# Block maxima of the attention scores from copies of 32 rows, with TensorE making the two neighbouring copied slots together

### Which function is being tuned?

```python
def reference(x, ...):
    xn = _layernorm(x, axis=-1)
    x = x + attn(xn, ...) + ffn(xn, ...)

def attn(x, Wq, bq, Wk, bk, Wv, bv, Wo, bo, attn_scale):
    q = (x @ Wq.T + bq).reshape(B, T, H, D)
    k = (x @ Wk.T + bk).reshape(B, T, H, D)
    v = (x @ Wv.T + bv).reshape(B, T, H, D)
    scores = jnp.einsum('bqhd,bkhd->bhqk', q, k) * attn_scale[0]
    mask = _chunk_mask(T, CHUNK)          # blocks of 64; later keys are masked
    scores = jnp.where(mask[None, None], -jnp.inf, scores)
    attn = jax.nn.softmax(scores, axis=-1)
    out = jnp.einsum('bhqk,bkhd->bqhd', attn, v).reshape(B, T, C)
    return out @ Wo.T + bo

def ffn(x, Wr, W1, b1, W2, b2, fw1, fb1, fw2, fb2):
    scores, experts = jax.lax.top_k(jax.nn.softmax(xf @ Wr), TOP_K)
    y_fb = gelu(xf @ fw1 + fb1) @ fw2 + fb2
    for e in range(N_EXPERTS):
        # ranks among the eligible tokens; the first CAP are kept
        idx = jnp.nonzero(keep, size=CAP, fill_value=0)[0]
        h = gelu(xf[idx] @ W1[e] + b1[e])
        y = y.at[idx].add((h @ W2[e] + b2[e]) * (w_e[idx] * valid)[:, None])
    # tokens over the capacity take y_fb instead
```

### Which lines change?

The maxima stage no longer reads the 72-row layout. It has copies of its own, mq and mk, of 32 rows for each head: two parts of q against two of k, four groups of heads side by side on the 128 partitions. Of the 20 slots of a batch 14 (before: 10) are copied by ScalarE and 6 (before: 10) reduced by VectorE; the slots go in the order copied, copied, reduced. TensorE makes the two copied neighbours together: the products of both, then the masks of both, with one mask matmul for each bank. Three slots of PSUM go round. The batches run in natural order, the full 72-row operands of the first two attention batches are loaded later in the stage, the experts' stores move from GpSimd's to SyncE's queue, and the loops of the stage are unrolled. In the attention the heads are paired differently, v has a narrower layout whose frame GpSimd sets at the start of the stage, and its sum is written in two operations. q's blocks in memory are 6 for a batch instead of 5.

```diff
-QBLOCKS = 2 * NPARTS - 1
+QBLOCKS = 2 * NPARTS
+MLOADS = 16
...
+
+        def load_m(sp, n):
+
+            for hq in range(G):
+                heads = slice(G * hq, G * (hq + 1))
+                for a in range(2):
+                    rows, slot = slice(32 * hq + 16 * a, 32 * hq + 16 * (a + 1)), n % 2
+                    q0, k0 = (n * QBLOCKS + 1 - a) * P, n * NPARTS * P
+                    sp.dma_start(mq[rows, slot, :, :].rearrange("r g t -> r (g t)"),
+                                 qp_d[q0:q0 + 2 * P, :].rearrange("(r h) t -> r h t", h=H)[:, heads, :]
+                                 .rearrange("r g t -> r (g t)")).then_inc(b_ld[slot], 16)
+                    sp.dma_start(mk[rows, slot, :, :].rearrange("r g t -> r (g t)"),
+                                 kp_d[k0:k0 + 2 * P, :].rearrange("(r h) t -> r h t", h=H)[:, heads, :]
+                                 .rearrange("r g t -> r (g t)")).then_inc(b_ld[slot], 16)
...
+                                                                (kp_d, NPARTS, 1, 0, 0, NPARTS), (qp_d, QBLOCKS, 0, 4, 0, 2)):
                             sp.dma_start(d[bass.ds((n * blocks + first) * P, some * P), :].rearrange("(j p) t -> p j t", p=P),
-                                         parts[:, k, m, 0:some, :]).then_inc(s_st[k], 16)
+                                         parts[:, k, m, part:part + some, :]).then_inc(s_st[k], 16)
                 for k in range(2):
-                    sp.wait_ge(s_st[k], 48 * (B // 2) + 1)
+                    sp.wait_ge(s_st[k], 64 + 1)
+                    load_m(sp, k)
+                for k in range(2):
+                    sp.wait_ge(s_st[k], 64 * (B // 2) + 1)
                     sp.wait_ge(s_xst[k], 16 * (B // 2) + 1)
                 for j in range(2):
...
 
         NS = H * 10 // 8
-        HS = NS // 4
+        NY = 14
+        NX = NS - NY
+        HY = NY // 2
+        RS = 3
+        NCP = 3
         TS = 17
         EX0 = (0, 10)
...
+        ORDER = [s for j in range(NX) for s in (2 * j, 2 * j + 1, NY + j)] + list(range(2 * NX, NY))
+        AT = {s: t for t, s in enumerate(ORDER)}
+
+        def slot_blocks(s):
+            out = []
+            if s < 8:
+                for b in range(2):
+                    out.append((b, 2 * (s % 2) + b, s // 2, 0, 0, 4, 0))
+            elif s < 16:
+                for qt, at in ((1, 0), (3, 3)):
+                    for b in range(2):
+                        out.append((b, 2 * (s % 2) + b, (s - 8) // 2, qt, qt, 4 - qt, at))
+            else:
+                for j in range(2):
+                    for b in range(2):
+                        out.append((b, 2 * (s % 2) + b, 2 * ((s - 16) // 2) + j, 2, 2, 2, 2 * j))
+            return out
+
+        def diagonals(s):
+            return slice(0, 1) if s < 8 else slice(0, 4, 3) if s < 16 else slice(0, 4, 2)
+
+        def slot_bank(n, t):
+            return 2 * ((n * NS + t) % RS)
 
         cm = ExitStack()
...
+                def next_m(p):
+
+                    sp.wait_ge(b_s, (p - 1) * NS)
+                    load_m(sp, p)
...
-
-                sp.wait_ge(b_st[1], 16 * (B // 2) + 1)
-                load_shifts(sp, 0, 0)
+                sp.wait_ge(s_sc, 16 * TOPK * NT)
+                expert_rows(0)
+                expert_rows(1)
+                for e in range(2, E):
+                    sp.wait_ge(s_y2, e - 1)
+                    expert_weights(e)
+                    expert_rows(e)
...
-                dve.sem_inc(b_m, 2)
-                dve.sem_inc(b_q, 1)
-                dve.sem_inc(b_h, 1)
-                dve.sem_inc(b_sh, 1)
-                dve.sem_inc(s_y2c, 1)
-
-                def odd_maxima(n, k, h, step):
-
-                    dve.wait_ge(b_q, 3 * (2 * n + h) + step + 4)
+                def reduce_slot(n, t):
...
+                def halve(n, y):
+
+                    dve.wait_ge(b_cp, n * NY + y + 1)
+                    if n >= 1 and y % HY == 0:
+                        dve.wait_ge(b_q, 3 * (2 * (n - 1) + y // HY) + 1)
+                    dve.tensor_tensor(half[:, y // HY, y % HY, :, :], cp[:, (n * NY + y) % NCP, :, 0:P // 2],
+                                      cp[:, (n * NY + y) % NCP, :, P // 2:], ALU.max).then_inc(b_h, 1)
+
+                def fold(n, h, step):
+
+                    done = 3 * (2 * n + h) + step
+                    if done:
+                        dve.wait_ge(b_q, done)
                     if step == 0:
-                        dve.wait_ge(b_h, 2 * HS * n + HS * (h + 1) + 2)
+                        dve.wait_ge(b_h, n * NY + (h + 1) * HY)
                         dve.tensor_tensor(quarter[:, :, :, :], half[:, h, :, :, 0:P // 4], half[:, h, :, :, P // 4:],
                                           ALU.max).then_inc(b_q, 1)
                     elif step == 1:
                         dve.tensor_tensor(eighth[:, :, :, :], quarter[:, :, :, 0:P // 8], quarter[:, :, :, P // 8:],
                                           ALU.max).then_inc(b_q, 1)
                     else:
-                        odd = blkmax[:, k, :].rearrange("p (t o b) -> p t o b", o=2, b=8)[:, HS * h:HS * (h + 1), 1, :]
-                        dve.tensor_reduce(odd, eighth[:, :, :, :], AX.X, ALU.max).then_inc(b_q, 1)
...
-                        if s in extra:
-                            extra[s]()
-
-                def expert_out(e, j):
-                    dve.wait_ge(s_y2, e + 3)
-
-                    dve.wait_ge(s_yst, e + 1)
+                def maxima(n, extra):
+                    if n:
+                        finish(n - 1, -1)
+                    for t in range(NS):
+                        if t % 3 == 2:
+                            j = t // 3
+                            reduce_slot(n, t)
+                            halve(n, 2 * j)
+                            halve(n, 2 * j + 1)
+                            if n:
...
+                def copy_slot(n, t):
+                    y = n * NY + ORDER[t]
+                    act.wait_ge(b_s, n * NS + t + 1)
+                    if y >= NCP:
+                        act.wait_ge(b_h, y - NCP + 1)
+                    bank = slot_bank(n, t)
+                    act.activation(cp[:, y % NCP, :, :],
+                                   pm[:, bank:bank + 2, :].rearrange("p a (b c) -> p (a b) c", c=P), ACT.Copy).then_inc(b_cp, 1)
 
                 def gelu(e, j, c):
...
-                def scores(n, k, s):
-
-                    pe.wait_ge(b_cp if s % 2 else b_m, n * (NS // 2) + s // 2 + 1)
-                    fresh = set()
-                    for h, qt, kt, m, at in slot_pieces(s):
-                        bank, c0 = slot_bank(s) + at // 4, (at % 4) * P
-                        pe.matmul(pm[:, bank, c0:c0 + m * P], qT[0:QROWS, k, h, qt * P:(qt + 1) * P],
-                                  kT[0:QROWS, k, h, kt * P:(kt + m) * P],
-                                  start=bank not in fresh, stop=False, skip_group_check=True)
-                        fresh.add(bank)
-                    for h, qt, kt, m, at in slot_pieces(s):
-                        bank, c0 = slot_bank(s) + at // 4, (at % 4) * P
-                        if kt == qt:
-                            mm = pe.matmul(pm[:, bank, c0:c0 + P], ident_bf[:, :], hide[:, :],
-                                           start=False, stop=True, skip_group_check=True)
+                def slot_free(n, t):
+                    g = n * NS + t
+                    if g >= RS:
+                        m, u = divmod(g - RS, NS)
+                        s = ORDER[u]
+                        if s < NY:
+                            pe.wait_ge(b_cp, m * NY + s + 1)
+                        else:
+                            pe.wait_ge(b_m, m * NX + s - NY + 1)
+
+                def products(n, t):
+                    s, bank, fresh = ORDER[t], slot_bank(n, t), set()
+                    for b, hq, hg, qt, kt, m, at in slot_blocks(s):
+                        rows = slice(32 * hq, 32 * (hq + 1))
+                        pe.matmul(pm[:, bank + b, at * P:(at + m) * P], mq[rows, n % 2, hg, qt * P:(qt + 1) * P],
+                                  mk[rows, n % 2, hg, kt * P:(kt + m) * P],
+                                  start=b not in fresh, stop=False, skip_group_check=True)
+                        fresh.add(b)
+
+                def masks(n, t):
+                    s, bank = ORDER[t], slot_bank(n, t)
+                    for b in range(2):
+                        d = pm[:, bank + b, :].rearrange("p (n c) -> p n c", c=P)[:, diagonals(s), :]
+                        mm = pe.matmul(d, ident_bf[:, :], hide[:, :].unsqueeze(1).to_broadcast([P, 1 if s < 8 else 2, P]),
+                                       start=False, stop=True, skip_group_check=True)
                     mm.then_inc(b_s, 1)
 
+                def scores(n, t):
+
+                    together = {0: (t, t + 1), 1: (), 2: (t,)}[t % 3]
+                    for u in together:
+                        slot_free(n, u)
```

(123 more changed lines are left out.)

305 lines of the change are left out of this document (132 added, 173 removed).

### Where does the old version spend its time?

How to read it: one execution, slowest core, us unless ns; L and a number is a source line. 1 busy time by engine, 2 the same in 40 slices (tenths; PEclk the granted TensorE clock), 3 DMA queues, 4 the chain that set the end, 5 groups by cost and what they waited for, 6 DMA issues and landing times. The chain is left out here.

```text
span 544.8 us, 11481 instructions
## 1 busy us (share of the span) xinstructions
PE 454.3 (83%) x3735; PEld 277.0 (51%) x3735; DVE 396.6 (73%) x804; ACT 318.8 (59%) x380; POOL 248.0 (46%) x260
## 2 busy tenths in 40 slices
PE   1789970579999933998999964999998999999994
PEld 0466640447867722776677752244444434443442
DVE  7988864599999950996788880557767776677774
ACT  1377740145565621555365643588886888888780
POOL 7521201006777778771100103762717274756571
PEclk9899995569999975999799995599999999999997
DMA  7545558713765605738476110037374654747101
GB/s 203 204 168 193 193 186 182 159 35 89 194 132 114 139 3 146 152 93 195 96 171 138 60 26 20 25 81 153 86 143 102 120 124 91 169 93 152 36 1 39
DMA packets 39614, 64.12 MB, mean 118 GB/s; under 512 B 7915, under 2 KB 32445, under 8 KB 37549
## 3 DMA queue, kind: packets, MB, share of 16 engines
q1 hardware_dynamic: 33548, 59.48, 45.3%
q0 software_dynamic: 4736, 3.93, 3.0%
q10 hardware_dynamic: 1296, 0.30, 0.3%
HBM read 49.77 MB, written 19.69 MB: 127 GB/s over the span
## 5 line engine op out<-in xcount | busy, mean ns | idle before, releaser
L1350 ACT ACTIVATE pb<-ps 128x1024 f32<-128x1024 f32 x160 | 155.4, 1024 | 35.3 <-PE ps L1468 35.3
L1382 DVE TENSOR_TENSOR pb<-pb,keep_min 128x512 f32<-128x512 f32 (+1 forms) x160 | 106.7, 678 | 68.0 <-ACT pb L1350 67.7
L1014 ACT ACTIVATE cp<-pm 128x1024 bf16<-128x1024 f32 x80 | 81.9, 1024 | 91.0 <-PE pm L1081 87.3
L889 DVE TENSOR_REDUCE blkmax<-pm 128x8 f32<-128x1024 f32 x80 | 97.5, 1218 | 44.7 <-PE pm L1081 43.9
L1074 PE MATMUL pm<-kT,qT 72*128 72x128 bf16 (+3 forms) x704 | 102.9, 275 | 22.3 <-DMA kT<-kp_d 20.1
L1468 PE MATMUL ps<-qT,kT 74*128 74x384 bf16 (+3 forms) x512 | 98.5, 314 | 7.8 <-ACTq L1340 7.2
L1486 PE MATMUL po<-pb,v_s 128*32 128x512 f32 (+3 forms) x1024 | 91.4, 454 | 0.7 <-DVE pb L1382 0.7
L786 POOL DMA_INDIRECT xg_d<-xn_all,idx x64 | 63.8, 997 | 53.4 <-DVEq L966 34.2
L1074 PEld LDWEIGHTS pm<-kT,qT 72*128 72x128 bf16 x704 | 60.0, 101 | 53.8 <-issue 39.1
L1316 POOL DMA_INDIRECT g<-y_d,idx_s x64 | 70.7, 1105 | 24.2 <-issue 17.1
L1468 PEld LDWEIGHTS ps<-qT,kT 74*128 74x128 bf16 x512 | 38.5, 100 | 83.4 <-ACT pb L1350 48.9
(11 more groups left out here) (147 smaller groups left out, 593.1 us busy)
## 6 DMA issues: line engine op xcount, KB each, us to landing
qT<-qp_d SPq DMA_DIRECT2D x42, 384.0 KB
kT<-kp_d SPq DMA_DIRECT2D x42, 384.0 KB
w_s<-in_L_ffn_W_dram SPq DMA_DIRECT2D x16, 256.0 KB, 3.1
qp_d<-parts SPq DMA_DIRECT2D x8, 384.0 KB, 2.6
kp_d<-parts SPq DMA_DIRECT2D x8, 384.0 KB, 3.2
xT<-xnT_d SPq DMA_DIRECT2D x12, 256.0 KB, 10.5
x_all<-in_L_attn_x_dram SPq DMA_DIRECT2D x4, 512.0 KB, 4.7
xnT_d<-xnT SPq DMA_DIRECT2D x8, 256.0 KB, 3.2
```

Source lines behind the costliest of these rows:

```text
L889: dve.tensor_reduce(blkmax[:, k, s * 8:s * 8 + 8], pm[:, slot_bank(s):slot_bank(s) + 2, :].rearrange("p a (b c) -> p (a b) c", c=P), AX.X, ...
L1014: act.activation(cp[:, (s // 2) % 2, :, :], pm[:, 4:6, :].rearrange("p a (b c) -> p (a b) c", c=P), ACT.Copy).then_inc(b_cp, 1)
L1350: act.activation(pb[:, r, :], ps[:, s:s + 2, :].rearrange("p a c -> p (a c)"), ACT.Exp).then_inc(a_e, 1)
L1382: dve.tensor_tensor(v, v, m, ALU.min).then_inc(a_m, 1)
```

### What were the times without the change?

| | before |
|---|---|
| median time | 549.18 us (547.45 to 549.46, 3 runs) |
| profiled execution: time, span | 546.39 us, 544.8 us |
| TensorE busy | 454.3 us (83%), mean granted clock 0.907 |
| TensorE weight loads | 277.0 us (51%) |
| VectorE busy | 396.6 us (73%) |
| ScalarE busy | 318.8 us (59%) |
| GpSimd busy | 248.0 us (46%) |
| DMA | 64.12 MB, mean 118 GB/s |

### Did it help?

New time over old: 0.946, so faster.

| | before | after |
|---|---|---|
| median time | 548.44 us (547.45 to 549.46, 4 runs) | 519.49 us (518.2 to 529.23, 4 runs) |
| ratio to before, 95% interval | | 0.946, [0.943, 0.950] |
| profiled span | 544.8 us | 517.4 us |
| TensorE busy, mean granted clock | 454.3 us, 0.907 | 424.2 us, 0.915 |
| VectorE busy | 396.6 us | 377.1 us |

The times in the table are of all runs; ratios, and the medians of the experiments, leave out runs more than 1.5% above the fastest of the same kernel (here that of 529.23 us).

A forecast was written before the change was run, and what follows sets the result against it. TensorE was taken as busy throughout the expert half's second half. From 549.2 us, 7 (stage start), 5 (scatter sooner), 10 (expert half) and 4 (attention's wait) were subtracted, giving 523 us, range 506 to 539.

The forecast's parts named there:

- the overlap: Expert half: with 32 rows, four row groups may run side by side; TensorE could fall to about 21 us a batch.
- the pair's wait for two free buffers: Expert half: pairs made only when both buffers are free leave gaps in ScalarE's copies; estimate 24.5 us a batch.
- The start of the stage: Maxima stage: compact copies need only stores long done, so it begins near 92 instead of 99.5, 7 us earlier.
- The first expert: End of the scatter: experts start at 201 instead of 213.6, from the earlier stage start and quicker routing, 12 us in all.
- a quicker routing: Maxima stage: VectorE has fewer reductions, folds and halvings between routing steps, so the scatter comes 5 us sooner in the stage.
- The expert half: Last four batches of the maxima stage: 24.5 us a batch instead of about 27, a gain of 10 us.
- the gap ahead of attention: Before attention: in the new batch order the first shifts are long stored, so attention need not wait for them; 4 us.
- Attention: Last part of the kernel: stays as it is, with a few memsets ahead of it; no gain counted.
- The strongest way to a slower kernel: Expert half: no row-group overlap, the pair's serial chain and a 1.2 GHz clock give 34 us a batch, about 561 us; slower 0.05.

### Why was the prediction right, and where it missed?

The forecast was 523 us against 549, the measured medians are 519.5 against 548.4. The sum held, in part by luck: up to the first expert 7.3 us were gained where 12 were forecast, and attention, which was to stay as it is, gave 5.0 us that are not firmly the change's.

**The main cause is that matmuls on different groups of 32 rows run side by side in TensorE.** In the kernel before, TensorE was busy for all of the 54.6 us from 267.0 to 321.6, the second half of the expert half (the last four batches of the maxima stage), so its work there set the time. With the heads assigned so that the eight products of a pair of copied slots fall on one row group, and nothing else changed in columns or instructions, those products took 0.98 us instead of 0.34, a batch of the expert half 27.5 us instead of 24.4 (27.3 in the kernel before), and the kernel 552.0 us, 1.013 of the time before [1.007, 1.019]: all of the 29 us are gone. Fewer matmuls (512 products instead of 704, 320 masks instead of 512) and the shift of slots from VectorE to ScalarE (112 copied instead of 80) are in that kernel too and did not make it faster than before. I had called the overlap plausible because attention's matmuls on 32 columns overlap; for rows it was a guess then, and is shown now. The Trainium skill, in "TensorE: Matmul & The Clock Gate", Part 3 on packing small matmuls by row and column tiling, says that matmuls whose operands start at different multiples of 32 partitions run concurrently. The trace agrees: eight matmuls take 0.34 us on four groups and 0.98 on one, a factor of 2.9.

**Making two slots together.** The prediction named the pair's wait for two free buffers as a cost and took 24.5 us a batch; 24.4 was measured. Made slot by slot, so that two row groups run at a time instead of four, a batch took 25.7 us: the pairing itself is worth 5.1 us in the expert half. That kernel's runs took 526.9 to 538.4 us; the profiled one, 533.7 us, also holds a first expert 3.7 us later and a clock that stayed low for 20 us at the start of attention instead of 5, which the pairing is not shown to cause.

**The start of the stage (forecast 7 us, measured 4.2): the term that was too large.** I had let the data set the start, near 92 us. It was SyncE: it issues 32 small loads at 0.46 us each before the barrier between the stages, the last at 93.3 us, and TensorE waits for that barrier until 95.3. With the 16 loads of the second batch issued behind the barrier the stage started at 88.7 us and the kernel took 515.9 us.

**The first expert (forecast 12 us earlier, measured 7.3).** The 5 us forecast from a quicker routing came (the first scatter 19.5 us into the stage instead of 25.1; which of the savings on VectorE gave them was not tested). Beside the late start, 2.6 us were lost behind it: the scatter took 83.8 us from first to last instead of 82.1, and the first expert came 7.7 us after the last scatter instead of 6.9. I had not looked at what moving attention's operands does: 4.6 MB are now loaded from 150 us on, ahead of the small copies for the fifth batch, issued at 164 and landed at 197. TensorE waited 10.1 us for them. With those operands loaded in the expert half this wait was gone, but the same bytes then delayed the later experts' rows, and the kernel took 530.9 us. How much of the 2.6 us they cost stays open: in three profiles with the operands ahead of the copies (the changed kernel twice, and a kernel that loads attention's shifts last) the first expert started at 203.7, 206.3 and 212.1 us, with them behind at 203.3. The experts' rows are asked for when the scatters' completion is signalled. That was 4.1 and 9.6 us after the end of the last scatter instruction where the DMA engines were 93 and 95% busy from 197 to 200 us, and 1.1 us after it where they were 37 and 41% busy, once with the operands ahead and once behind. The Trainium skill, in "DMA: Bandwidth & Descriptors", section on queues, rings and completion order, says that the write that signals a DMA's end lands only after every earlier write of that DMA engine, across its queues. The four traces agree with it.

**The expert half (forecast 10 us, measured 11.4) and the gap ahead of attention (forecast 4, measured 3.8)** came as said.

**Attention (forecast unchanged, measured 5.0 us shorter): the term that was missing.** Its work is the same (ScalarE busy for 160.6 us before, 160.4 after); the granted clock after the gap was 0.50 for 20 us before, and low for only 5 us after, which makes the first attention batch 23.7 us instead of 29.2. I had counted the gap and not the clock behind it. How firmly this gain belongs to the change stays open. With gaps of 11.4 and 12.0 us ahead of attention the clock was low for long both times, but with gaps of about 8 us it was low for 5 us in three profiles and for longer in three, up to 27 us, so the length of the gap alone does not decide. With the shifts loaded last, which brought the 11.4 us gap back, the median was 522.0 us, ratio 0.945 to the kernel before, where the changed kernel has 0.946.

**The strongest way to a slower kernel**, no overlap, was priced at 561 us, and the kernel with the products on one row group took 552.0. Its sign was right and its place was wrong: I had put the loss in the expert half, at 34 us a batch and a clock of 1.2 GHz. There a batch took 27.5 us, and the clock was 1.00 from the second batch on. More was lost in the fallback half (the first four batches), which at a clock of 0.68 to 0.72 no longer fitted behind the scatter and, with the loads that SyncE issues behind it, moved the first expert from 206.3 to 225.3 us.

### What carries over to other kernels?

Where TensorE is the limit and the contraction is short, lay the operands out so that matmuls that follow each other start at different groups of 32 partitions, and issue as many of them together as there are groups: 0.34 us against 0.98 for eight here. Each group wrote to a PSUM bank of its own in these kernels; no run tried it otherwise. Then count what the layout costs elsewhere: many small DMAs ahead of a barrier are paid on the issuing queue (32 times 0.46 us; with 16 of them behind the barrier the stage started 6.6 us sooner), and a large prefetch delayed the small transfers behind it in both places tried: the next batch's copies in one, the experts' rows in the other. A term with an idle gap has a second part, the clock after the gap, and it should get a range of its own.

### What did the runs show of the hardware?

- The granted clock fell while TensorE was busy: with one row group at a time it was 0.68 with 23.0 of 23.0 us busy (187 to 210 us), and 0.72 with 21.7 us. In the kernel before, with 72 rows, the stretch from 137 to 165 us had 1.00 with 27.1 us of 28 busy. In the expert half of the one-group kernel it was 1.00 again, with 26.6 of 27.5 us busy. So busy time in the profile and the granted clock do not go together; what decides was not measured.
- After the same gap of about 8 us at the same place the granted clock stayed low for 5 us in three profiles, for 20 us in one and for 27 us in one (the slowest run of its kernel), with TensorE busy for 19.7 of the 20 us and 26.9 of the 27; in one more it rose within the first 5 us and fell again for 10 us, with TensorE busy for all of the 10.
- The same kernel had the copies for its fifth batch at 197.1 us in one run and at 205.8 in another, and its first expert 5.8 us apart; a kernel that differs only behind that point had them at 193.2 and 203.7.
